# A scan's last states: from a GpSimd copy to a DMA issued by SP

## The edit

The copy on GpSimd is taken out. SP issues a DMA from the last column of the four tiles to `state` once the four scans of a step are done: 128 rows of four single elements, each 2 KB apart in `h`. The semaphore `state_saved` becomes three, one for each slot of the ring, since transfers in flight together may end in any order. SP's work for the next unit, which stood in a loop over units, is placed in a loop over steps: at step 1 the spread of C, at 4 the store of delta, at 5 the first spread of delta and the loads, at 9 and 10 the other spreads.

```diff
-    def saves_to(n):
+    def saves_on(n):
 
         g, m = divmod(n, STEPS)
-        return (g - g // NCHUNK) * STEPS + (m if goes_on(g) else 0)
+        return (g - g // NCHUNK) * (STEPS // H_RING) + (m // H_RING + 1 if goes_on(g) else 0)
...
-        state_saved, hc_ready, summed = sem("state_saved"), sem("hc_ready"), sem("summed")
+        state_saved, hc_ready, summed = [sem(f"state_saved{q}") for q in range(H_RING)], sem("hc_ready"), sem("summed")
...
-            for g in range(units - 1):
-                spread_c(g + 1)
-                store_delta(g + 1)
-                spread_delta(g + 1, 0)
-                if folds(g + 1):
-                    load_prev(g + 1)
-                if g + 2 < units:
-                    load(g + 2)
-                spread_delta(g + 1, 1)
-                spread_delta(g + 1, 2)
+            def save_state(n):
+
+                g, m = divmod(n, STEPS)
+                if goes_on(g):
+                    eng.wait_ge(scanned, (n + 1) * NI)
+                    eng.dma_start(state[:, m * NI:(m + 1) * NI], h[:, n % H_RING, :, T - 1], allow_slow_non_contiguous=True).then_inc(state_saved[n % H_RING], 16)
+
+            for n in range(units * STEPS):
+                g, m = divmod(n, STEPS)
+                if g + 1 < units:
+                    if m == 1:
+                        spread_c(g + 1)
+                    if m == 4:
+                        store_delta(g + 1)
+                    if m == 5:
+                        spread_delta(g + 1, 0)
+                        if folds(g + 1):
+                            load_prev(g + 1)
+                        if g + 2 < units:
+                            load(g + 2)
+                    if m in (9, 10):
+                        spread_delta(g + 1, m - 8)
+                save_state(n)
...
                 pool.wait_ge(scanned, (n + 1) * NI)
-                if goes_on(g):
-                    pool.tensor_copy(state[:, m * NI:(m + 1) * NI], h[:, n % H_RING, :, T - 1]).then_inc(state_saved, 1)
...
-                    wait(dve, state_saved, saves_to(n - H_RING + 1) if n >= H_RING else 0)
+                    if n >= H_RING:
+                        wait(dve, state_saved[n % H_RING], 16 * saves_on(n - H_RING))
```

## What the kernel has to compute

```python
h = einsum('bchw,dc->bdhw', x, in_proj_w)           # then depthwise conv, silu
xs = stack([xr, xt, xr[..., ::-1], xt[..., ::-1]])   # 4 directions, L = 4096
x_dbl = einsum('bkdl,kcd->bkcl', xs, x_proj_weight)  # dt rows, Bs, Cs
delta = softplus(dts + dt_projs_bias)
A = -exp(A_logs)
def step(hstate, inp):
    dl, ul, bl, cl = inp
    hstate = exp(dl[..., None] * A) * hstate + (dl * ul)[..., None] * bl[:, :, None, :]
    y = einsum('bkdn,bkn->bkd', hstate, cl)
    return hstate, y
_, ys = lax.scan(step, h0, (delta_t, u_t, B_t, C_t))
ys = ys + Ds * u                                     # directions summed, layer norm, projection
```

## Where the time went without the edit

| what | before |
|---|---|
| median of three runs | 25599.84 us (25597.26 to 25621.22) |
| the profiled execution's own time | 25619.33 us |
| its span in the profile | 25617.4 us |
| its mean granted TensorE clock | 0.971 |
| busy over the span: TensorE, VectorE, ScalarE, GpSimd | 86%, 88%, 79%, 85% |

### Its profile

One profiled execution on the slowest core, in us unless ns is written; L12 is line 12 of the kernel. 1 busy time (PEld: TensorE's weight loads), 2 busy tenths in 40 slices (PEclk: granted clock), 3 DMA queues, 4 the chain that ended last, 5 costly groups with the idle time before them and its releaser, 6 DMA issues. The chain is left out here.

```text
span 25617.4 us, 324037 instructions
## 1 busy us (share of the span) xinstructions
PE 22156.9 (86%) x104192; PEld 10130.7 (40%) x104192; DVE 22642.5 (88%) x20425; ACT 20191.0 (79%) x33916; POOL 21821.4 (85%) x10038
## 2 busy tenths in 40 slices
PE   8788888888888888888888888888899888888888
PEld 3344444444444444444444444443344333333332
DVE  8899999999999999999999999997511699999995
ACT  2499999999999999999999999995223566666662
POOL 1499999999999999999999999995012699999994
PEclk9899999999999999999999999999999999999999
DMA  6544444444444444444444444445423577777779
GB/s 204 189 104 113 114 102 108 116 104 108 116 107 104 115 110 103 110 113 104 112 115 104 109 116 103 107 116 155 145 89 104 181 229 230 230 229 230 230 231 297
DMA packets 1411313, 3654.68 MB, mean 143 GB/s; under 512 B 213364, under 2 KB 218488, under 8 KB 1306648
## 3 DMA queue, kind: packets, MB, share of 16 engines
q1 hardware_dynamic: 1310376, 3284.72, 45.4%
q10 hardware_dynamic: 99248, 349.22, 4.0%
HBM read 2781.87 MB, written 851.51 MB: 142 GB/s over the span
## 5 line engine op out<-in xcount | busy, mean ns | idle before, releaser
L887 DVE TENSOR_TENSOR_SCAN p_h<-p_dA,p_state,p_x_ps 128x512 f32<-128x512 f32 x10752 | 12853.5, 1258 | 356.5 <-PE p_x_ps L597 324.0
L850 POOL TENSOR_TENSOR p_hc<-p_h,p_c_sb 128x1536 f32<-128x1536 f32 (+1 forms) x3072 | 11743.8, 3825 | 138.9 <-PE p_y_ps L629 115.6
L597 PE MATMUL p_x_ps<-p_ident,p_scaled 128*128 128x128 f32 x49152 | 7802.9, 288 | 2201.3 <-DVE p_h L887 2005.5
L597 PEld LDWEIGHTS p_x_ps<-p_ident,p_scaled 128*128 128x128 f32 x49152 | 5336.6, 143 | 7870.9 <-DVE p_h L887 5393.6
L746 ACT ACTIVATE p_dA<-p_delta_rep,p_negA 128x512 f32<-128x512 f32 x12288 | 7991.4, 713 | 546.9 <-DVE p_h L887 536.9
L735 ACT ACTIVATE p_scaled<-p_duT,p_rowsT 128x384 f32<-128x384 f32 x11264 | 5908.4, 604 | 24.1 <-issue 0.4
L1596 DVE TENSOR_TENSOR_SCAN s_h<-s_dA,s_state,s_dbu 128x512 f32<-128x512 f32 x3056 | 3727.8, 1255 | 0.0
L1518 POOL TENSOR_TENSOR s_dbu<-s_du,s_b_sb 128x1024 f32<-128x1024 f32 x1537 | 3590.5, 2359 | 3.9 <-DVE s_h L1596 2.0
L629 PE MATMUL p_y_ps<-p_hc,p_fold 128*32 128x512 f32 x24576 | 3442.8, 634 | 151.5 <-POOL p_hc L850 149.7
L835 POOL TENSOR_TENSOR p_scaled<-p_duT,p_rowsT 128x1536 f32<-128x1536 f32 x1280 | 3533.3, 2760 | 5.6 <-ACT p_duT L722 5.6
L1431 ACT ACTIVATE s_dA<-s_delta,s_negA 128x512 f32<-128x512 f32 x3072 | 2023.0, 682 | 952.6 <-DVE s_h L1596 952.3
(11 more groups left out here) (197 smaller groups left out, 21510.5 us busy)
## 6 DMA issues: line engine op xcount, KB each, us to landing
s_b_sb<-rows SPq DMA_DIRECT2D x769, 1024.0 KB, 9.8
p_delta_rep<-delta SPq DMA_DIRECT2D x3072, 256.0 KB, 5.2
p_c_sb<-rows SPq DMA_DIRECT2D x1024, 256.0 KB, 4.8
p_u<-U SPq DMA_DIRECT2D x256, 768.0 KB
delta<-p_delta SPq DMA_DIRECT2D x256, 768.0 KB, 3.3
Y<-p_yo ACTq DMA_DIRECT2D x256, 768.0 KB, 4.2
s_c_sb<-rows SPq DMA_DIRECT2D x192, 1024.0 KB, 13.5
p_prev<-Y SPq DMA_DIRECT2D x128, 768.0 KB, 6.8
```

The lines of the kernel that those rows point to most:

```text
L597: last = pe.transpose(x_ps[:, tile % INPUTS, b * 128:(b + 1) * 128], scaled[:, x % 2, b, n % NJ * NI + i, :, :].rearrange("p r c -> p (r c ...
L850: pool.tensor_tensor(hc[:, n % 2, first:NI, :], h[:, n % H_RING, first:NI, :], c, ALU.mult).then_inc(hc_ready, 1)
L887: dve.tensor_tensor_scan(h[:, n % H_RING, i, :], dA[:, tile % DECAYS, :], x_ps[:, tile % INPUTS, :], initial, ALU.mult, ALU.add).then_inc( ...
```

## Measured

Change in run time: -0.46%.

The changed kernel takes 25492.76 us against 25608.58 us before, 116 us less: ratio 0.9954, 95% interval 0.9937 to 0.9972 (medians of four runs each). The forecast was 25,280 us, 320 us less; the direction was right and the size nearly three times too large.

What follows compares the result with a forecast made beforehand. The prediction took GpSimd to bound the first layer's scans: 25,600 us less 390 for the copies plus 50 to 100 for waits gives about 25,280 us, between 25,170 and 25,650.

Steps and rivals of the forecast that it cites:

- the engine that sets the pace: First layer's scans: GpSimd, busy 3947.44 of 4000 us, sets the pace, with about 0.9 us of air in a unit.
- the 390 us of the copies: GpSimd's queue in the first layer's scans: 2688 copies at 0.145 us each, all lying on the pacing engine.
- The price of a copy: GpSimd's queue: a copy takes 0.145 us of it, though the copy shows 187 ns; GpSimd needs 1.7 us less in a unit.
- The share that comes through: First layer's units: a quarter of the gain goes to waits among GpSimd, ScalarE and VectorE, 50 to 100 us.
- What the transfers cost: DMA queue: 2688 transfers of 512 single elements, estimated 3 to 5 us each alone, with two steps, some 10 us, to land.
- feared to land behind the spreads of delta: DMA queue: transfers land late, VectorE waits 3 us in each of 256 units, about 26,000 us; slower had chance 0.19.

## Review

### Why the size of the gain was wrong

**What bounds the stage.** The forecast took GpSimd as the engine that sets the pace, from its busy share: 3947 of 4000 us. That held for part of a unit only (a unit is twelve steps, 64.6 us). In steps 0 to 2 VectorE ran its scans with hardly a wait (0.02 us a unit in the kernel before), and in steps 3 to 5 it waited 2.34 us a unit, of that 2.19 for TensorE; afterwards it waited 2.51 us there, so the change freed nothing in these steps. TensorE, busy 3432 us in the same stretch, has no term in the forecast; its average leaves it some 9 us free in a unit. But its work is not spread evenly. At steps 2 and 3 it has the matmul for dt, the spread of C and, in three directions of four, an extra matmul (D times u, or the partner direction's sum) beside the turns of the inputs and the sums over the states.

One way in which a late GpSimd reaches the scans is the scaled inputs that it makes, which TensorE turns for the scans. The waits of these turns for them in the whole stage, before (us in total, times, longest us):

```profile
PE p_x_ps L597 <- POOL p_scaled L835: 114.2, 130, 1.2
```

After:

```profile
PE p_x_ps L610 <- POOL p_scaled L848: 20.4, 32, 0.8
```

That is 94 us less, near the 116 us that the kernel gained. The trace before thus held a sign that far less than the 390 us of the copies was to be won, though no exact measure: without the extra matmul, of which more below, the same wait fell by 128 us (179.5 to 51.7) and the time by 201.

**The price of a copy.** It was put at 0.145 us of GpSimd's queue, 1.5 us for a mean unit. GpSimd's busy time in a unit fell from 63.78 to 62.41 us, by 1.37 us, or 0.13 us a copy at 10.5 copies a unit (12 in seven units of eight): close, and not what failed.

**The share that comes through.** This is the step that failed. The forecast let a quarter of the saving go to waits, judging by the idle time of ScalarE and VectorE. In fact GpSimd's wait grew from 0.83 to 1.78 us a unit, 0.95 of the 1.37 us, and the unit shrank by 0.41 us, from 64.61 to 64.20. So 30% came through, where the forecast counted on three quarters and more of the copies' price. Over 256 units 0.41 us are 105 us, against the measured 116. The growth is above all the wait of GpSimd's multiplication by C for TensorE's sums, which free its output buffer: 26.3 to 89.8 us in a stretch of 4000 us.

**The cause.** The time set free on GpSimd turned into a wait for TensorE's sums early in the unit, most of it where the extra matmul met a stretch in which TensorE's granted clock was 1.2 instead of 2.4 GHz. That the transfers did not eat it is shown: with neither copies nor transfers the kernel took 25491.23 us, level with the changed one at 25492.76, so there was no more to win from the copies, whatever replaced them. That the extra matmul has a part is shown too: with it left out of both kernels, the change was worth 201 us instead of 116 (25530.1 to 25329.5), and the direction that has no such matmul gained 1.07 us a unit, the three others 0.14 to 0.24. The part of the clock is read from the traces, as no run sets the clock. In the three directions with the extra matmul, units at 2.4 GHz throughout gained 0.78 us (64.23 to 63.45), which leaves them level with the fourth direction (63.41); units with a part at 1.2 GHz, two in three, gained nothing (64.87 to 64.95), and GpSimd waited 2.52 us in such a unit on average. In one of them the extra matmul took 1.91 us instead of 1.02, and GpSimd waited 2.81 us for the sums behind it instead of 1.15. The Trainium skill, Perfetto Trace Analysis, Optimization Strategy, says that a kernel can have several regimes, in which the most-contended engine changes over time; this trace agrees, within a unit of 64 us.

**What the transfers cost.** They were feared to land behind the spreads of delta, which would have made the kernel slower. They landed in 2.0 us in the median and 7.9 us at worst, with some 10 us to do it in, and cost nothing that shows in the time.

**What stays open.** Saving by DMA in steps 3 to 5 alone gave 31 us (the interval of its ratio, 0.9983 to 1.0001, takes in no gain at all), in the nine others 96 us: about in proportion to the copies. Why the place of a copy in the unit matters so little was argued from the share of units in which GpSimd waits, and not isolated. The turns' wait for GpSimd does not give these gains by itself: with steps 3 to 5 alone it fell from 114.2 to 45.6 us, more than the 31 us that the kernel gained. Without the extra matmul 57% of GpSimd's saving came through (0.78 of 1.37 us a unit), as in the units at 2.4 GHz with it; whether the dt matmul and the spread of C hold back the rest, or the scans that VectorE runs without a wait in steps 0 to 2, was not tried. In the unit looked at, TensorE had itself waited 0.61 us for such a scan shortly before the sums that GpSimd waited for. What made the clock fall in some units and not in others was not sought.

### What to carry to other kernels

A busy share of 98.7% says that an engine leaves little idle time, not that time taken off it shortens the loop: ask where in the loop it already waits, for whom, and in what share of the rounds, for there the saving ends. An engine at 86% can pace a few steps of twelve, so before spending the savings of another, look at the timeline of those steps for a stretch without gaps, at what stands in the queue ahead of the work waited for, and at the granted clock there. A sign of what a late engine costs can be read beforehand, in the waits of the others for it (114.2 us here). Units that differ in one operation, as the four directions here, or in the granted clock, are a comparison that the trace holds already.

### What the runs showed that was not expected

Transfers of single 4-byte elements were cheap here. By the page, the share that the queue q1 has of 16 engines rose from 45.4% of 25617.4 us to 48.7% of 25501.3 us; that is some 12,600 us of engine time for 1,419,264 packets, about 9 ns each, and a transfer of 512 elements landed in 2.0 us (median) where the kernel's transfers of 32 KB took 1.8 us.

The scans of the second layer, whose code is the same, show longer durations in the profile. Page lines of VectorE, before:

```profile
L1596 DVE TENSOR_TENSOR_SCAN s_h<-s_dA,s_state,s_dbu 128x512 f32<-128x512 f32 x3056 | 3727.8, 1255 | 0.0
```

After:

```profile
L1608 DVE TENSOR_TENSOR_SCAN s_h<-s_dA,s_state,s_dbu 128x512 f32<-128x512 f32 x3056 | 4042.5, 1461 | 0.0
```

The mean goes from 1255 to 1461 ns, yet from the first scan of that layer to its last it is 4946.3 us before and 4945.8 us after: here longer records cost no time. The change is not the cause: in the kernel before with nothing but the extra matmul left out, the mean was 1470 ns, and in the two kernels with part of the steps by DMA, on another chip, 1267 and 1264 ns. What the cause is was not sought.
